# Edge stage of a graph layer: summing 512 message columns in one matmul and 8 denominator columns in a second, read in place, instead of two matmuls of 260 columns over a packed copy

## The chip, the core and the metric

The kernel runs on one core of one Trainium2 chip. The metric is the device time of one execution in microseconds; the time before is the median of three runs.

## The reference

One layer over 6250 nodes with 512 features and 100,000 edges (`src`, `dst`, sorted by `dst`). What bears on the change is the edge part of the graph attention:

```python
e = el[src] + er[dst]                       # one score per edge and head, 8 heads
e = where(e >= 0, e, 0.2 * e)
exp_e = exp(e - segment_max(e, dst)[dst])
denom = segment_sum(exp_e, dst)             # 8 numbers per node
msg = feat_v[src] * (exp_e / denom[dst])    # 512 numbers per edge: 8 heads of 64
rst = segment_sum(msg, dst)
x = x + rst + linear_attention(xn)          # then a mixture of 8 experts on top
```

The kernel sums the unnormalised messages and the denominators per node and divides later.

## The kernel before

Everything runs in stages on one core, and each engine has its own program; they meet at semaphores.

1. Scores, projections (the value rows go to the table `v_table` in HBM), the linear attention, the expansion of the destination scores and a segmented maximum. These fill the span up to the edge stage. At their end `e_el` holds `exp_e` for all edge tiles, 8 numbers per edge: tile k lies at columns 8k to 8k+7 of `e_el_flat`, one edge per partition.
2. **The edge stage**, the one that is changed. There are 832 steps (`ST`), each for one pair of an edge tile (128 edges) and a node tile (128 nodes). Three tables in SBUF say for step t which edge tile it is (`k_tab`), and whether it ends a node tile and which (`turn_tab`).
   - GpSimd (`values`) issues one indirect DMA per step, which gathers 128 rows of 512 floats from `v_table` into one of 16 slots of `vg` (`U = 16`). Every eighth step it first copies eight columns of row numbers into `idx`. It may reuse a slot once the VectorE has multiplied it sixteen steps before.
   - VectorE (`step`) builds, for every four steps (`V = 4`), the one-hot matrices `hot` (edge to node, L995). Per step it waits until the matmul of four steps before is done, copies the 8 values of the edge tile behind the message columns (`pv[:, b, D:D + H]`, L1001), waits for the gather, and writes the products into `pv[:, b, 0:D]` (L1003). `pv` has four slots of 520 columns. For every four steps its sequencer reads four entries of `k_tab` into registers (`looked_up`, L325).
   - TensorE (`step`) waits for the product and sums the 128 edges into nodes: two f32 matmuls of 260 columns (`HALF`) into `bank[0]` and `bank[1]` (L1302). Each stands in the trace as two MATMULs and two weight loads of the same `hot` matrix. Every four steps its sequencer reads four entries of `turn_tab` (L325). Where a step ends a node tile, two empty matmuls close the sums (L1291), ScalarE copies both banks into `fin` (L615) and stores 260 KB to `agg` (L618), and two more empty matmuls open the next sums. That happens 49 times.
3. The expert stage, tile by tile, begins when all steps are summed and stored. SP reads `agg` back.

The order within an engine is that of the program; nothing is planned at run time except the branch on the end of a node tile.

Of the kernel before, what the change touches and what calls it, by code (L numbers as in the profile page):

```python
# [20 lines left out]
ACT = mybir.ActivationFunctionType  # L21
AX = mybir.AxisListType
ENGINE = mybir.EngineType

P = 128
N, D, E = 6250, 512, 100000
H, HF = 8, 64
# [7 lines left out]
ET = CH * CJ  # L35
# [9 lines left out]
HALF = (D + H) // 2  # L45
V = 4
# [34 lines left out]
def wait_past(eng, sem, t, lag):  # L81

    if not isinstance(t, int) or t >= lag:
        eng.wait_ge(sem, t + (1 - lag))
# [7 lines left out]
def later(t, lag):  # L92

    return not isinstance(t, int) or t >= lag


def gps_layer(nc, x, src_cols, dst_cols, dst_rows, w_src, b_src, w_dst, b_dst, w_val, b_val, attn_l,
# [7 lines left out]
    def rows(dram, t):  # L105
        return dram[bass.ds(t * P, P), :]

    with ExitStack() as ctx:
        def sb(name, shape, dt=F32):
            return ctx.enter_context(nc.sbuf_tensor(name, shape, dt))  # L110

        def sem(name):
            return ctx.enter_context(nc.semaphore(name))
# [6 lines left out]
        zeros = sb("zeros", [1, D], BF16)  # L120
# [6 lines left out]
        k_tab = sb("k_tab", [1, ST], U16)  # L127
# [39 lines left out]
        def at(off, *shape, dt=None):  # L167
            n = int(np.prod(shape))
            assert off + n <= ARENA, (off, shape)
            v = arena[:, off:off + n]  # L170
            if dt is not None:
                v = v.bitcast(dt)
            if len(shape) == 2:
                v = v.rearrange("p (a b) -> p a b", a=shape[0])
            elif len(shape) == 3:
                v = v.rearrange("p (a b c) -> p a b c", a=shape[0], b=shape[1])
            return v
# [7 lines left out]
        o = ph_a  # L185
# [26 lines left out]
        o = 0  # L212
# [20 lines left out]

        o = 0
        vg = at(o, U, D); o += U * D
        pv = at(o, V, D + H); o += V * (D + H)
        hot = at(o, 2, V, P); o += 2 * V * P
        fin = at(o, 2, D + H); o += 2 * (D + H)
        assert o <= 2 * CL
# [4 lines left out]
        o = rows_at  # L244
# [16 lines left out]
        o = ph_a + (ET + NT) * H + 12 * P  # L261
# [25 lines left out]
        e_el_flat = e_el.rearrange("p k h -> p (k h)")  # L287

        bank = [ctx.enter_context(nc.psum_tensor(f"bank{i}", [P, D], F32)) for i in range(7)]
# [4 lines left out]
        def s(name):  # L294
            if name not in sems:
                sems[name] = sem(name)
            return sems[name]
# [25 lines left out]
        def looked_up(engine, table, t, n, top):  # L323

            return nc.values_load_multi_w_load_instructions(  # L325
                table[0:1, bass.ds(t, n)], engines=(engine,), min_val=0, max_val=top,
                skip_runtime_bounds_check_because="the tables count edge tiles and node tiles, whatever dst holds")[1]
# [166 lines left out]
        def _(act):  # L494
# [115 lines left out]
            def finish(t, slot, r):  # L610
                act.wait_ge(s("tile_sum"), t + 1)
                if later(t, 2):
                    act.wait_ge(s(f"fin_st{slot}"), r * 16)
                for i in range(2):
                    last = act.activation(fin[:, slot, i * HALF:(i + 1) * HALF], bank[i][:, 0:HALF], ACT.Copy)  # L615
                last.then_inc(s("tile_out"), 1)
                act.wait_ge(s("tile_out"), t + 1)
                act.dma_start(rows(agg, t), fin[:, slot, :]).then_inc(s(f"fin_st{slot}"), 16)  # L618
            turns(act, finish)


# [47 lines left out]
        def _(dve):  # L669
# [167 lines left out]
            for j in range(KC):  # L837
                for i in range(2):
                    b = (2 * j + i) % 4
                    dve.tensor_copy(kvt_diag[i * HF:(i + 1) * HF, j, b * HD:(b + 1) * HD],  # L840
                                    kvt_acc[i * HF:(i + 1) * HF, j, i * HD:(i + 1) * HD])
            for c in range(2):
                for b in range(4):
                    r_ = slice(b * HD, (b + 1) * HD)
                    last = dve.tensor_scalar(ks_diag[r_, c, r_], ones[r_, r_], ks_acc[r_, c:c + 1], None, ALU.mult)
# [146 lines left out]
            def step(t, j, r):  # L992
                if j % V == 0:
                    wait_past(dve, s("step_mm"), t, V + 1)
                    dve.tensor_tensor(hot[:, j // V % 2], col_no[:].unsqueeze(1).broadcast_to([P, V, P]),  # L995
                                      dst_local[:, bass.ds(t, V)].unsqueeze(2).broadcast_to([P, V, P]), ALU.is_equal)
                if j % V == 0:
                    places[:] = looked_up(ENGINE.DVE, k_tab, t, V, ET - 1)
                k, b = places[j % V], j % V
                wait_past(dve, s("step_mm"), t, V)  # L1000
                dve.tensor_copy(pv[:, b, D:D + H], e_el_flat[:, bass.ds(k * H, H)])  # L1001
                dve.wait_ge(gathered[j], (r + 1) * 16)
                dve.tensor_tensor(pv[:, b, 0:D].rearrange("p (h f) -> p h f", h=H),  # L1003
                                  vg[:, j, :].rearrange("p (h f) -> p h f", h=H),
                                  e_el_flat[:, bass.ds(k * H, H)].unsqueeze(2).broadcast_to([P, H, HF]),
                                  ALU.mult).then_inc(s("step_pv"), 1)
            turns(dve, step, ST, U)


# [112 lines left out]
        def _(pe):  # L1122
            def product(dst, pairs, opened=True, closed=True):

                n = len(pairs)
                for i, (a, b) in enumerate(pairs):
                    last = pe.matmul(dst, a, b, start=(opened and i == 0), stop=(closed and i == n - 1))  # L1127
                return last
# [14 lines left out]
            for i in range(2):  # L1143
                last = product(bank[4 + i][:, 0:ST // 2], [(ones[0:NT - 1, :], s_cnt[0:NT - 1, i * (ST // 2):(i + 1) * (ST // 2)])])
            last.then_inc(s("tab_mm"), 1)
            pe.wait_ge(s("weights_in"), WEIGHT_DMAS * 16)
            for c in range(KC):
                for j in range(8):
                    last = product(bank[c][:, j * HF:(j + 1) * HF], [(s_wqt[:, j, c * P:(c + 1) * P], r_diag)])
# [66 lines left out]
            for c in range(2):  # L1216
                last = product(bank[c][:], [(kvt_diag[:, j, :], wo[:, j, :]) for j in (2 * c, 2 * c + 1)])
# [42 lines left out]
            for g in range(-(-CJ // 4)):  # L1260
                if g >= 4:
                    pe.wait_ge(s("tp_el_out"), g - 3)
                for i in range(min(4, CJ - 4 * g)):
                    last = pe.transpose(bank[g % 4][:, i * P:(i + 1) * P], e_el_flat[:, (4 * g + i) * P:(4 * g + i + 1) * P], ident[:])
# [3 lines left out]
            for i in range(3):  # L1268
                last = pe.transpose(bank[5][0:1, i * P:(i + 1) * P], edge_first[:, i:i + 1], ident[:])
# [10 lines left out]
            for g in range(-(-CJ // 4)):  # L1280
                if g >= 4:
                    pe.wait_ge(s("tp_m_out"), g - 3)
                for i in range(min(4, CJ - 4 * g)):
                    last = pe.transpose(bank[g % 4][:, i * P:(i + 1) * P], t_el[:, (4 * g + i) * P:(4 * g + i + 1) * P], ident[:])
# [2 lines left out]


            def empty(opened, closed):
                for i in range(2):  # L1290
                    last = pe.matmul(bank[i][:, 0:HALF], zeros[0:1, 0:P], zeros[0:1, 0:HALF], start=opened, stop=closed)  # L1291
                return last

            ends = []

            def step(t, j, r):
                if j % V == 0:
                    ends[:] = looked_up(ENGINE.PE, turn_tab, t, V, NT)
                turn = ends[j % V]
                pe.wait_ge(s("step_pv"), t + 1)  # L1300
                for i in range(2):
                    last = pe.matmul(bank[i][:, 0:HALF], hot[:, j // V % 2, j % V, :], pv[:, j % V, i * HALF:(i + 1) * HALF],  # L1302
                                     start=False, stop=False)
                last.then_inc(s("step_mm"), 1)
                with pe.If(turn):
                    empty(False, True).then_inc(s("tile_sum"), 1)
                    pe.wait_ge(s("tile_out"), turn)
                    empty(True, False)
            empty(True, False)
            turns(pe, step, ST, U)  # L1310
            empty(False, True)

# [107 lines left out]
```

## Time and profile before

| | |
|---|---|
| median of three runs | 4143.2 us (4142.48 to 4150.17) |
| the profiled execution, first to last instruction | 4147.6 us (the profile gives no time outside this span) |
| stretch 0 to 1599.2 us | all that precedes the edge stage |
| stretch 1599.2 to 2885.9 us | the edge stage, 1286.7 us |
| stretch 2885.9 to 4147.6 us | the expert stage |
| TensorE clock, mean | 0.892 of full speed |

The profiled execution is 4.4 us, or 0.1%, above the median of the runs. An engine's busy time leaves out its sequencer's work: waits, branches, and the reading of table entries into registers. Matmul spans overlap, so that start-to-start distances say more of the rate than durations. The chip issues weight loads (PEld) ahead of running matmuls.

### The profile page before, as it was taken

The numbers are of one execution on the slowest core, as the hardware profiler recorded it, in microseconds if no ns is written. First come the engines' busy times: TensorE is split into PE (matmuls) and PEld (weight loads), VectorE is DVE, ScalarE is ACT, GpSimd is POOL, SyncE is SP. The second block draws the span as 40 slices with busy tenths as digits, with TensorE's granted clock in tenths as the row PEclk, the third lists the DMA queues.
The fourth block names the chain that finished last, engine by engine and source line by source line (L and its number), as shares of the span: only waits on it lengthen the run. The fifth ranks groups of instructions, "written<-read, shape, count | busy, mean of one in ns | idle before, by whom it ended". The sixth has DMA issues, their size and how long they took to land.

```text
span 4147.6 us, 57624 instructions
## 1 busy us (share of the span) xinstructions
PE 3339.3 (81%) x15076; PEld 2539.2 (61%) x15077; DVE 2128.9 (51%) x4609; ACT 953.3 (23%) x2844; POOL 1858.5 (45%) x2032
## 2 busy tenths in 40 slices
PE   6888888867555524777777877776999999999999
PEld 6876777643344423444454555554888888888887
DVE  5522222237655576656556666666544444444444
ACT  1223222221255531000000000001333333333332
POOL 2477777777772004777777777775000000000000
PEclk9988888879755557999999999998999999999999
DMA  4311111125500005666666666665000001010000
GB/s 146 79 41 38 41 41 38 40 51 149 110 5 1 0 0 180 166 175 176 171 181 180 182 186 187 188 186 168 29 31 31 31 31 33 31 36 31 31 31 18
DMA packets 173537, 359.56 MB, mean 87 GB/s; under 512 B 52880, under 2 KB 56976, under 8 KB 173376
## 3 DMA queue, kind: packets, MB, share of 16 engines
q0 software_dynamic: 91648, 221.42, 20.7%
q1 hardware_dynamic: 72256, 119.95, 9.4%
q10 hardware_dynamic: 9600, 17.78, 1.2%
q8 instruction: 17, 0.28, 0.0%
q14 instruction: 16, 0.13, 0.0%
HBM read 307.24 MB, written 51.78 MB: 87 GB/s over the span
## 4 chain that ended last, share of the span: by engine, by line
PE 49%; issue 18%; POOL 13%; DMA 8%; DVE 6%; ACT 2%; ACTq 2%; POOLq 1%; SPq 1%; DVEq 0%
PE bank L1127 42%; POOL arena L479 12%; DMA arena<-v_table,idx 5%; PE bank L1132 4%; DMA x_mix<-arena 3%; ACTq L325 2%; PE bank_b L1249 1%; PE bank L1249 1%; DVE arena L1003 1%; POOL idx L475 1%; ACT ends_step L544 1%; PE bank L1302 0%; SPq L368 0%; DMA arena<-in_dst_cols 0%; DVE arena L792 0%
## 5 line engine op out<-in xcount | busy, mean ns | idle before, releaser
L1302 PE MATMUL bank<-arena 128*128 128x260 f32 x3328 | 953.8, 425 | 285.8 <-DVE arena L1003 271.7
L479 POOL DMA_INDIRECT arena<-v_table,idx x832 | 913.1, 1097 | 320.6 <-issue 211.1
L1302 PEld LDWEIGHTS bank<-arena 128*128 128x128 f32 x3328 | 625.7, 203 | 605.4 <-DVE arena L1003 509.1
L458 POOL DMA_INDIRECT got_el<-el_table,idx_el x784 | 777.2, 991 | 271.1 <-issue 235.5
L1003 DVE TENSOR_TENSOR arena<-arena 128x512 f32<-128x512 f32 x832 | 575.4, 692 | 440.4 <-DMA arena<-v_table,idx 439.6
L488 POOL TENSOR_SCALAR inv<-ag 128x1 f32<-128x1 f32 x49 | 10.9, 223 | 1182.5 <-DVE ag L1037 1182.5
L1132 PE MATMUL bank<-ident,arena 128*128 128x128 f32 x1470 | 254.1, 298 | 140.4 <-issue 57.8
L1127 PE MATMUL bank<-arena 128*128 128x64 f32 (+4 forms) x1248 | 283.0, 375 | 61.3 <-DVE arena L854 52.0
L1132 PEld LDWEIGHTS bank<-ident,arena 128*128 128x128 f32 x1470 | 201.0, 157 | 203.7 <-issue 145.6
L1127 PE MATMUL bank<-w_hi,xt_hi 128*128 128x512 f32 x784 | 324.9, 414 | 0.0
L615 ACT ACTIVATE arena<-bank 128x260 f32<-128x260 f32 x98 | 32.6, 384 | 1254.0 <-PE bank L1291 1254.0
L1127 PE MATMUL bank<-w_hi,ht_hi 128*128 128x512 f32 x784 | 316.1, 403 | 2.8 <-DVE ht_lo L1079 2.8
L1079 DVE TENSOR_TENSOR ht_lo<-bank,ht_hi 128x512 fp32r<-128x512 f32 x196 | 135.2, 690 | 340.1 <-ACT ht_hi L650 339.9
L1127 PE MATMUL bank<-w_hi,ht_lo 128*128 128x512 f32 x784 | 307.9, 393 | 0.0
L1127 PE MATMUL bank<-w_lo,xt_hi 128*128 128x512 f32 x784 | 307.5, 392 | 0.0
L1127 PE MATMUL bank<-w_lo,ht_hi 128*128 128x512 f32 x784 | 307.0, 392 | 0.0
L1127 PE MATMUL bank<-w_hi,xt_lo 128*128 128x512 f32 x784 | 305.1, 389 | 0.0
L1127 PEld LDWEIGHTS bank<-arena 128*128 128x128 f32 x1248 | 224.7, 253 | 123.0 <-issue 78.3
L1127 PE MATMUL bank<-er_parts,arena 128*128 x832 | 120.7, 199 | 138.1 <-issue 138.0
L650 ACT ACTIVATE ht_hi<-bank 128x512 fp32r<-128x512 f32 x196 | 117.3, 599 | 447.8 <-PE bank L1132 447.8
L1127 PEld LDWEIGHTS bank<-er_parts,arena 128*128 128x128 bf16 x832 | 86.5, 104 | 189.4 <-issue 165.0
L475 POOL COPY idx<-ends_step 128x8 int32 (+1 forms) x104 | 46.2, 445 | 324.6 <-ACT arena L607 324.2
(228 smaller groups left out, 5078.2 us busy)
## 6 DMA issues: line engine op xcount, KB each, us to landing
arena<-in_x SPq DMA_DIRECT2D x147, 256.0 KB, 2.8
arena<-v_table,idx POOLq DMA_INDIRECT x832, 3.8
agg<-arena ACTq DMA_DIRECT2D x49, 260.0 KB, 3.7
arena<-agg SPq DMA_DIRECT2D x49, 260.0 KB, 2.7
got_el<-el_table,idx_el POOLq DMA_INDIRECT x784
v_table<-arena SPq DMA_DIRECT2D x49, 256.0 KB, 2.1
x_mix<-arena SPq DMA_DIRECT2D x49, 256.0 KB, 2.9
arena<-x_mix SPq DMA_DIRECT2D x49, 256.0 KB, 2.8
```

Source lines behind the costliest of these rows:

```text
L325: return nc.values_load_multi_w_load_instructions(table[0:1, bass.ds(t, n)], engines=(engine,), min_val=0, max_val=top, skip_runtime_bound ...
L458: pool.indirect_dma_start(got_el[:, slot, c, :], None, el_table, bass.IndirectOffsetOnAxis(ap=idx_el[:, slot, c:c + 1], axis=0))\
L475: pool.tensor_copy(idx[:, j:j + 8], ends_step[:, 0, bass.ds(t, 8)]).then_inc(s("step_idx"), 1)
L479: pool.indirect_dma_start(vg[:, j, :], None, v_table, bass.IndirectOffsetOnAxis(ap=idx[:, j:j + 1], axis=0))\
L544: last = act.activation(ends_step[:, :, bass.ds(t * U + i, 1)], ends_of[:, :, bass.ds(k, 1)], ACT.Copy)
L650: act.activation(ht_hi[:, q % 2, :], bank[4][:], ACT.Copy).then_inc(s("ex_hhi"), 1)
L1003: dve.tensor_tensor(pv[:, b, 0:D].rearrange("p (h f) -> p h f", h=H), vg[:, j, :].rearrange("p (h f) -> p h f", h=H), e_el_flat[:, bass.ds ...
L1079: dve.tensor_tensor(ht_lo[:, q % 2, :], bank[4][:], ht_hi[:, q % 2, :].bitcast(F32), ALU.subtract)\
L1127: last = pe.matmul(dst, a, b, start=(opened and i == 0), stop=(closed and i == n - 1))
L1132: last = pe.transpose(dst[:, c * P:(c + 1) * P], src[:, c * P:(c + 1) * P], ident[:])
L1249: last = pe.transpose(turned_hot[slot][:, i * P:(i + 1) * P], hot_b[:, slot, i, :], ident_b[:])
L1302: last = pe.matmul(bank[i][:, 0:HALF], hot[:, j // V % 2, j % V, :], pv[:, j % V, i * HALF:(i + 1) * HALF], start=False, stop=False)
```

## The change

The eight denominator columns are no longer copied behind the products. `pv` shrinks to four slots of 512 columns, the VectorE's copy (L1001) is gone, and its wait for the matmul of four steps before stands directly ahead of the wait for the gather. TensorE reads the eight columns in place from `e_el_flat`, for which its sequencer now reads `k_tab` too, four more entries every four steps. The first matmul of a step has 8 columns into `bank[1]`, the second 512 columns into `bank[0]` and carries the semaphore. The empty matmuls and ScalarE's copies follow the same division, 512 and 8.

```diff
-        pv = at(o, V, D + H); o += V * (D + H)
+        pv = at(o, V, D); o += V * D
...
-                for i in range(2):
-                    last = act.activation(fin[:, slot, i * HALF:(i + 1) * HALF], bank[i][:, 0:HALF], ACT.Copy)
-                last.then_inc(s("tile_out"), 1)
+                act.activation(fin[:, slot, 0:D], bank[0][:], ACT.Copy)
+                act.activation(fin[:, slot, D:D + H], bank[1][:, 0:H], ACT.Copy).then_inc(s("tile_out"), 1)
...
                 wait_past(dve, s("step_mm"), t, V)
-                dve.tensor_copy(pv[:, b, D:D + H], e_el_flat[:, bass.ds(k * H, H)])
                 dve.wait_ge(gathered[j], (r + 1) * 16)
...
             def empty(opened, closed):
-                for i in range(2):
-                    last = pe.matmul(bank[i][:, 0:HALF], zeros[0:1, 0:P], zeros[0:1, 0:HALF], start=opened, stop=closed)
-                return last
-
-            ends = []
+                pe.matmul(bank[0][:], zeros[0:1, 0:P], zeros[0:1, 0:D], start=opened, stop=closed)
+                return pe.matmul(bank[1][:, 0:H], zeros[0:1, 0:P], zeros[0:1, 0:H], start=opened, stop=closed)
+
+            ends, tiles = [], []
 
             def step(t, j, r):
                 if j % V == 0:
                     ends[:] = looked_up(ENGINE.PE, turn_tab, t, V, NT)
-                turn = ends[j % V]
+                    tiles[:] = looked_up(ENGINE.PE, k_tab, t, V, ET - 1)
+                turn, k = ends[j % V], tiles[j % V]
                 pe.wait_ge(s("step_pv"), t + 1)
-                for i in range(2):
-                    last = pe.matmul(bank[i][:, 0:HALF], hot[:, j // V % 2, j % V, :], pv[:, j % V, i * HALF:(i + 1) * HALF],
-                                     start=False, stop=False)
-                last.then_inc(s("step_mm"), 1)
+                pe.matmul(bank[1][:, 0:H], hot[:, j // V % 2, j % V, :], e_el_flat[:, bass.ds(k * H, H)], start=False, stop=False)
+                pe.matmul(bank[0][:], hot[:, j // V % 2, j % V, :], pv[:, j % V, :], start=False, stop=False)\
+                    .then_inc(s("step_mm"), 1)
                 with pe.If(turn):
```

## Rows read from the trace of the kernel before

**Rows 1.** The three stretches; busy us of each engine, clock, DMA share, GB/s.

```profile
1599.20:2885.90 1286.70, 987.10 (x3523) 636.34 (x3523) 777.79 (x1872) 32.61 (x98) 959.25 (x936) 0.94 0.65 186
```

**Rows 2.** The page's groups of the whole span: busy, mean ns, idle before, releaser.

```profile
L1302 PE MATMUL bank<-arena 128*128 128x260 f32 x3328 | 953.8, 425 | 285.8 <-DVE arena L1003 271.7
L479 POOL DMA_INDIRECT arena<-v_table,idx x832 | 913.1, 1097 | 320.6 <-issue 211.1
...
L1003 DVE TENSOR_TENSOR arena<-arena 128x512 f32<-128x512 f32 x832 | 575.4, 692 | 440.4 <-DMA arena<-v_table,idx 439.6
...
L475 POOL COPY idx<-ends_step 128x8 int32 (+1 forms) x104 | 46.2, 445 | 324.6 <-ACT arena L607 324.2
```

**Rows 3.** Who waited for whom, 1700 to 2850 us: total, times, longest.

```profile
DVE arena L1003 <- DMA arena<-v_table,idx: 391.0, 575, 2.3
...
DVE arena L1001 <- PE bank L1302: 30.8, 50, 1.4
POOL arena L479 <- DVE arena L1003: 29.1, 60, 2.0
```

**Rows 4.** Timeline, two gathers while VectorE is idle.

```profile
1604.14 0.95 POOL L479 DMA_INDIRECT arena<-v_table,idx  x1 [0.31 <-issue]
1605.40 0.95 POOL L479 DMA_INDIRECT arena<-v_table,idx  x1 [0.30 <-issue]
```

**Rows 5.** Timeline, 2848 to 2852 us: gathers beside multiplications.

```profile
2847.93 0.69 DVE L1003 TENSOR_TENSOR arena<-arena 128x512 f32<-128x512 f32 x1 [0.76 <-DMA arena<-v_table,idx]
2848.37 1.07 POOL L479 DMA_INDIRECT arena<-v_table,idx  x1 [0.30 <-issue]
2848.54 0.17 DVE L1001 COPY arena<-arena 128x8 f32 x1
...
2850.93 0.69 DVE L1003 TENSOR_TENSOR arena<-arena 128x512 f32<-128x512 f32 x1 [0.80 <-DMA arena<-v_table,idx]
2851.17 1.27 POOL L479 DMA_INDIRECT arena<-v_table,idx  x1 [0.30 <-issue]
```

**Rows 6.** Timeline, 2428 to 2430 us: a gather beside the copy alone.

```profile
2428.92 0.95 POOL L479 DMA_INDIRECT arena<-v_table,idx  x1 [0.31 <-issue]
2429.02 0.17 DVE L1001 COPY arena<-arena 128x8 f32 x1 [0.62 <-PE bank L1302]
```

**Rows 7.** Timeline, 2003 us: a multiplication straight behind the copy.

```profile
2003.39 0.16 DVE L1001 COPY arena<-arena 128x8 f32 x1
2003.46 0.68 DVE L1003 TENSOR_TENSOR arena<-arena 128x512 f32<-128x512 f32 x1
```

**Rows 8.** Line L325, 2000 to 2040 us, each engine's table reads: ns min/median/max.

```profile
L325 PEldq TENSOR_LOAD <-turn_tab x7: 983/987/1511, 1998.8 to 2035.1; - x7
```

**Rows 9.** Timeline: one step's matmuls alone, and two steps' in a row.

```profile
2012.01 1.15 PE L1302 MATMUL bank<-arena 128*128 128x260 f32 x4 [1.26 <-DVE arena L1003]
...
2869.49 2.02 PE L1302 MATMUL bank<-arena 128*128 128x260 f32 x8
```

**Rows 10.** Timeline, 3006 us, TensorE: matmuls of 16 columns (expert stage).

```profile
3006.55 0.26 PE L1127 MATMUL bank<-wr_r,xt_lo 128*128 128x16 f32 x1
3006.66 0.26 PE L1127 MATMUL bank<-wr_r,xt_hi 128*128 128x16 f32 x1
```

**Rows 11.** Timeline, 123 us, the same shape in plain f32 of the score stage.

```profile
122.70 1.73 PE L1127 MATMUL bank<-arena 128*128 128x16 f32 x8
```

**Rows 12.** Timeline, 2868 us: the end of a node tile.

```profile
2868.02 0.39 PE L1291 MATMUL bank<-zeros 1*128 1x260 bf16 x2
...
2868.45 0.67 ACT L615 ACTIVATE arena<-bank 128x260 f32<-128x260 f32 x2 [13.01 <-PE bank L1291]
2869.16 0.11 PEld L1291 LDWEIGHTS bank<-zeros 1*128 1x128 bf16 x2 [1.04 <-ACT arena L615]
```

**Rows 13.** Line L479, 1700 to 2850 us: us from issue to landing.

```profile
DMA to landing us min/median/max: 3.3/3.8/5.5
```

**Rows 14.** The page's groups: ScalarE reading 512 columns of a bank (expert stage).

```profile
L650 ACT ACTIVATE ht_hi<-bank 128x512 fp32r<-128x512 f32 x196 | 117.3, 599 | 447.8 <-PE bank L1132 447.8
```

## Prediction

> **What bounds the kernel now.** I looked first at how the span falls into stages. The edge stage takes 1286.7 of 4147.6 us [rows 1], and the change touches nothing outside it. Within it no engine looks full at first: TensorE is busy for 987 us, GpSimd for 959, VectorE for 778. So the busy shares don't decide, and I went to the groups of instructions. GpSimd's gathers are busy for 913.1 us, the idle time straight ahead of them is 320.6, and the 104 copies of row numbers take 46.2 [rows 2]. The sum is 1279.9 us, all but 7 of the stage. The idle time is not waiting for another engine: two gathers beside an idle VectorE also stand 0.30 us apart, put down to "issue" [rows 4]. The list of waits has 60 waits of GpSimd for the multiplication, 29.1 us in all [rows 3], 0.49 each; part of that is the same fixed gap under another name. GpSimd thus issues gathers without a break, one per 1279.9 / 832 = 1.538 us, and this is the bound. The other two engines wait. VectorE's multiplication waited for a landing 575 times, 391 us in all, and for TensorE 50 times, 30.8 us in all [rows 3]; TensorE sat idle for 271.7 us for want of a product [rows 2]. The slack between GpSimd and the others is the sixteen slots of `vg`: a landing takes 3.8 us [rows 13], 2.5 periods, so VectorE may fall some 12 steps behind before GpSimd has to wait.
>
> **How GpSimd's own duration depends on VectorE.** A gather takes 0.95 us alone [rows 4] but 1.097 on average [rows 2]: 0.152 x 832 = 126 us of the stage. The timeline shows why. In one case the multiplication ended 0.25 us after the gather began and the gather took 1.07; in another it ended 0.45 after and the gather took 1.27 [rows 5]. The end is 0.20 later and so is the gather's: it is held up until the running multiplication ends. So VectorE reaches the bound after all, by way of the moments at which it multiplies. The copy that is removed is not in that sum: one ran from 0.10 to 0.27 us of a gather, with no multiplication there, and the gather took 0.95 [rows 6]; in the case at 2848 us a copy began before the hold-up was over, and the law of the multiplication's end still gives the duration [rows 5].
>
> The Trainium skill ("SBUF — State Buffer", section Who interferes with whom) says that an fp32 copy from SBUF to SBUF on VectorE can take both of its port pairs and then locks GpSimd out of writing descriptors for the whole instruction, and supposes that an operation on two tensors does not stall them. This case's trace shows the opposite for both, 0.95 us beside the copy and 1.27 beside the multiplication. By the page, removing 832 copies would free GpSimd; by the rows it frees nothing.
>
> **The change, part by part.**
>
> *VectorE's copy goes.* 832 copies of 0.16 us. Where the multiplication waits for its gather (575 of the 747 in that stretch, 77%), the copy was done before and its removal changes nothing. In the other 23%, about 190 steps, the multiplication starts 0.07 us behind the copy [rows 7] and now starts that much earlier. If a gather is held up by it, that gather is shorter by 0.07. Bounds: nothing, and 190 x 0.07 = 13 us. I take a third, -4 us, since a landing and its multiplication span about three gathers, so that only one in three of these lies on the chain that sets GpSimd's pace. The wait for the matmul of four steps before stays, now with the gather's wait behind it; nothing is moved past a queue.
>
> *TensorE's matmuls.* The columns stay at 520 per step, in four MATMULs as before. Two of 8 columns replace part of the long ones, and under them the next weight load can't hide. Neither an 8-column f32 matmul nor its dynamic read is in the trace; the nearest rows have 16 columns, and start 0.11 us apart at best [rows 10] and 0.21 at worst (1.73 us for eight) [rows 11]. So a step costs 2 x 0.11 = 0.22 us more, at most 0.43, less the few columns that they carry. Alone, a step goes from 1.15 to 1.37 us; in a row, from 0.88 (2.02 less 1.15) to 1.10 [rows 9]. I take the low value, since these rows follow one another at full clock as the edge stage's do. Either way it is under the 1.54 us of GpSimd. Below nothing it can't be: no column is saved.
>
> *TensorE's second table read.* One read of four entries takes 0.99 us of its sequencer, 1.51 at most [rows 8]. The second comes behind the first, 208 times, 206 us in all. It delays the first step of each four by up to 1.0 us (1.5 with the long one). Behind that step are queued the next three, and VectorE waits for them only through the four slots of `pv`. Afterwards TensorE catches up 1.54 - 1.10 = 0.44 us per step. Four steps take 4 x 1.10 = 4.4 us in a row, against 6.15 of GpSimd; the lateness is gone before the next read. Cost on the path: nothing, hidden under GpSimd's gathers. If TensorE could not run its queue while its sequencer reads, four steps would cost 4.4 + 2 x 0.99 = 6.4 us, and the cover would be gone.
>
> *End of a node tile.* Today TensorE is idle for 1.04 us between the two pairs of empty matmuls, while ScalarE's two reads take 0.67 together [rows 12]. A read of 512 columns takes 0.60 [rows 14] and one of 8 starts behind it; 0.6 to 0.8 together, 49 times: -4 to +7 us off the path, taken as nothing because VectorE has slots in hand. The waits of VectorE for TensorE, 50 in that stretch, about as many as node tiles end in it, will grow: I expect 1 to 2 us each in place of 0.6, and they are paid from the 12 steps of slack. Only the last tile is on the path: 0.2 us for its last step and 0.1 for the read, +0.3.
>
> **Sum.** -4 + 0.3 = about -4 us, from the profiled 4147.6 to 4144; from the median of the runs, 4143.2, to 4139.5. I say 4140.
>
> **The rivals.**
>
> *The time stays because GpSimd is the bound* (my forecast, a change within 0.2%, 8.3 us, about what a measurement of this kernel can tell): 4135 to 4151. For it: the sum of 1279.9 us.
>
> *TensorE becomes the bound* (slower). Mechanism: the two table reads are not hidden, four steps take 6.4 us or more, and each node tile adds its 1.04 + 0.39 us. It decides from the point where four steps exceed 6.15 us less the share of a tile's end, 4 x 1.4 / 17 = 0.34, thus 5.8 us. Price: (6.4 - 5.8) x 208 = 125 us, 4268; with partial hiding, 4180. Against it: steps in a row at 0.88 us show that matmuls do run from the queue. Chance 0.08.
>
> *VectorE's lateness makes more gathers meet a multiplication* (slower). After a wait for TensorE it multiplies without pause for some steps, and each gather then meets a running multiplication. Price: 49 tiles x 3 gathers x 0.15 = 22 us, 4165; more if it also happens after each table read. Against it: while VectorE waits, gathers take 0.95, which gives as much back. Chance 0.12.
>
> *Fewer meetings* (faster). Today's 0.152 us per gather is a state in which multiplications end at a bad moment; multiplications that start earlier or more scattered would lower it. A fifth less is 25 us, 4118. Chance 0.13.
>
> *The copy does hold up GpSimd* (faster): then up to 832 x 0.09 us, the part of a copy that outlasts the multiplication (2848.71 less 2848.62) [rows 5], would go for the two thirds of gathers that are held up, 50 us, 4093; for a tenth of them 8 us. Against it: the gather of 0.95 us beside a copy [rows 6]. Chance 0.12. (It is the Trainium skill's rule of SBUF — State Buffer, Who interferes with whom; by that rule this would be the outcome.)
>
> **How the numbers follow.** Mine has 0.55. Faster is 0.13 + 0.12 = 0.25; slower 0.12 + 0.08, 0.20. The range leaves out TensorE as the bound and the extreme of the copy: 4108 to 4172.
>
> **What would show it.** Right: gathers still without a break, 1279 us as a sum within 8; TensorE's steps 1.37 us alone; two table reads in a row on its sequencer; VectorE waiting longer for TensorE and no less for landings; the mean gather within 0.01 us of 1.097. Wrong: GpSimd waiting for the multiplication by more than 40 us, or a mean gather that differs: each 0.01 us of it is 8 us.

## The result and the profile after

The changed kernel is slower: 4172.3 us (median of four runs, 4168.9 to 4181.1) against 4145.0 of before (four runs too, the three of the table among them), a ratio of 1.0071 with a 95% interval of 1.0059 to 1.0083. The profiled executions, 4167.1 and 4147.6 us, differ by 19.5 us.

The edge stage in the table of stretches; its end is later, so the stretch is wider than in [rows 1]:

```profile
1599.20:2900.00 1300.80, 1085.43 (x3503) 538.94 (x3504) 697.56 (x1038) 31.94 (x96) 959.28 (x934) 0.91 0.62 184
```

The page's groups of the changed kernel, which answer to [rows 2]:

```profile
L479 POOL DMA_INDIRECT arena<-v_table,idx x832 | 916.3, 1101 | 320.3 <-issue 197.7
L1300 PE MATMUL bank<-arena 128*128 128x512 f32 x1664 | 996.7, 691 | 0.0
...
L1001 DVE TENSOR_TENSOR arena<-arena 128x512 f32<-128x512 f32 x832 | 574.0, 693 | 605.1 <-DMA arena<-v_table,idx 318.1
```

The waits from 1700 to 2850 us, against [rows 3]:

```profile
DVE arena L1001 <- DMA arena<-v_table,idx: 277.3, 357, 2.0
DVE arena L1001 <- PE bank L1300: 237.0, 259, 5.3
...
POOL arena L479 <- DVE arena L1001: 46.3, 101, 1.6
...
POOL idx L475 <- DVE arena L1001: 11.1, 6, 3.1
```

VectorE now waits for TensorE 259 times, 237 us, where it was 50 times and 31 us. At first sight the gathers are as before, 1.101 us on average against 1.097. But this mean hides two halves. Averaged over the first 600 gathers in the trace it is 1.115 us against 1.097, 11 us in all; over the last 232 it is 1.065 against 1.098, which gives 7.5 us back, and there GpSimd waits ahead of its copy of row numbers instead (last row). Over the whole stage, 1600 to 2890 us, that wait is 12.6 us:

```profile
L475 POOL COPY idx<-ends_step 128x8 int32 (+1 forms) x103 | 44.0, 427 | 13.1 <-DVE arena L1001 12.6
```

The timeline, at the end of the edge stage: the last gather, and SP's first read of `agg`, which opens the expert stage.

```profile
2890.34 1.05 POOL L479 DMA_INDIRECT arena<-v_table,idx  x1 [0.30 <-issue]
...
2908.32 0.35 SPq L401 DMA_DIRECT2D arena<-agg  x1
```

From the last gather to that read it is 18.0 us; in the kernel before it is 9.6 (2878.35 to 2887.95). So the 19.5 us split into +14.2 from the first to the last gather (1292.3 against 1278.1), +8.4 behind the last, -2.2 ahead of the first and -0.9 after. Of the +14.2, 12.7 come in the first 600 gathers (936.6 against 923.9), where the gathers are longer, and only 1.5 in the rest, where shorter gathers give back most of the 12.6 of waiting. These are the parts of one execution; what causes them, and what each cause is worth, the experiments have to say.

What the page hides is in the sequencers. Line L1000 of the changed kernel is the wait for the gather, L1001 the multiplication:

```profile
L1000 DVEq EVENT_SEMAPHORE  x690: 21/21/21, 1701.3 to 2848.2; - x173
```

```profile
L1001 DVE TENSOR_TENSOR arena<-arena x735: 682/692/768, 1699.9 to 2848.1; 128x512 f32<-128x512 f32 x184
L1001 DVEq FUSED_REGOPS  x734: 69/69/75, 1701.4 to 2848.0; - x184
```

In the kernel before, the register instruction that forms the address of the eight factors stood ahead of the copy and held the wait for the matmul of four steps before; the multiplication carried the gather's wait in itself. Without the copy that register instruction stands between the gather's wait and the multiplication. The two instruction streams of the first of the 16 slots say so:

```
before   L1001 ISA
         L1001 COPY arena<-arena 128x8
         L1003 TENSOR_TENSOR arena<-arena 128x512 [waits rows_gathered0]
after    L1001 ISA [waits rows_gathered0]
         L1001 TENSOR_TENSOR arena<-arena 128x512
```

In the other 15 slots there is one instruction more. The register instruction holds the wait for the matmul, and no register instruction or multiplication in these traces holds two waits, so the gather's wait has a semaphore instruction of its own (the L1000 row: 690 of 735 steps). At 2050 us of the changed kernel the trace has this semaphore instruction at 2050.666, the register instruction at 2050.735 and the multiplication at 2050.850: 0.18 us from the first to the last. Where VectorE was idle, the multiplication started 0.02 us behind the gather's landing before, 0.15 in the first slot of the changed kernel and 0.21 in the others. So of the 0.19 us more, some 0.12 are the register instruction and 0.07 the wait that stands alone.

Pairing the k-th gather with the k-th multiplication over all 832 steps, from start to start, the fifth percentile (called the quickest 5% below) is 3.52 us before and 3.70 after, the median 3.80 and 4.10. TensorE has the same: the 8-column matmul comes first and has a register address, so a register instruction takes the product's wait (`L1299 ISA [waits step_pv]`), where before the 260-column matmul carried it. The first weight load, where TensorE was idle, started 52 ns behind the product before; after, it was most often 144 or 68 ns.

How does a later multiplication make a gather longer? In all the traces a held-up gather ends 0.82 us after the end of the VectorE operation that it met (0.81 to 0.84 in nine of ten). Before, 530 of the 832 gathers were held up (took over 0.985 us), by 0.23 us on average. In the changed kernel 496 were, by 0.26 us.

### The profile page after: what moved, and what is told of

It is laid out like the page before. It is cut to its first block, busy times and chain, and to the rows that moved or that the text cites. A ratio compares the mean times of both kernels' runs of the same rounds, so it can differ in the third digit from the quotient of the medians.

```text
span 4167.1 us, 58813 instructions
## 1 busy us (share of the span) xinstructions
PE 3438.5 (83%) x15076; PEld 2442.2 (59%) x15077; DVE 2050.7 (49%) x3777; ACT 952.5 (23%) x2844; POOL 1858.4 (45%) x2032
## 4 chain that ended last, share of the span: by engine, by line
PE 58%; issue 15%; POOL 8%; DMA 8%; DVE 6%; ACT 2%; ACTq 2%; SPq 1%; POOLq 0%; DVEq 0%
PE bank L1125 42%; PE bank L1300 8%; POOL arena L479 7%; PE bank L1130 4%; DMA arena<-v_table,idx 4%; DMA x_mix<-arena 3%; ACTq L325 2%; PE bank L1299 1%; PE bank_b L1247 1%; PE bank L1247 1%; DVE arena L1001 1%; ACT ends_step L544 1%; SPq L368 0%; DMA arena<-in_dst_cols 0%; DVE arena L791 0%
## 5 line engine op out<-in xcount | busy, mean ns | idle before, releaser
L479 POOL DMA_INDIRECT arena<-v_table,idx x832 | 916.3, 1101 | 320.3 <-issue 197.7
L1300 PE MATMUL bank<-arena 128*128 128x512 f32 x1664 | 996.7, 691 | 0.0
L1001 DVE TENSOR_TENSOR arena<-arena 128x512 f32<-128x512 f32 x832 | 574.0, 693 | 605.1 <-DMA arena<-v_table,idx 318.1
L1299 PEld LDWEIGHTS bank<-arena 128*128 128x128 f32 x1664 | 326.1, 208 | 703.2 <-issue 701.4
L1299 PE MATMUL bank<-arena 128*128 x1664 | 276.4, 239 | 204.4 <-DVE arena L1001 151.9
L614 ACT ACTIVATE arena<-bank 128x512 f32<-128x512 f32 x49 | 29.3, 597 | 1276.6 <-PE bank L1289 1276.6
L1125 PEld LDWEIGHTS bank<-arena 128*128 128x128 f32 x1248 | 224.7, 253 | 124.8 <-issue 77.8
L1300 PEld LDWEIGHTS bank<-arena 128*128 128x128 f32 x1664 | 275.5, 208 | 0.0
```

Of the source, the lines that this page charges most:

```text
L479: pool.indirect_dma_start(vg[:, j, :], None, v_table, bass.IndirectOffsetOnAxis(ap=idx[:, j:j + 1], axis=0))\
L1299: pe.matmul(bank[1][:, 0:H], hot[:, j // V % 2, j % V, :], e_el_flat[:, bass.ds(k * H, H)], start=False, stop=False)
L1300: pe.matmul(bank[0][:], hot[:, j // V % 2, j % V, :], pv[:, j % V, :], start=False, stop=False)\
```

## The experiments

Each was timed against the kernel before on the same chip. The ratios are to the kernel before. The traces show one execution each, and executions of one kernel lie up to 19 us apart, so costs are taken from the ratios and the traces say where to look.

**1. The second table read alone** (`e1`).

```diff
                     ends[:] = looked_up(ENGINE.PE, turn_tab, t, V, NT)
+                    looked_up(ENGINE.PE, k_tab, t, V, ET - 1)
```

> The kernel before, with TensorE's sequencer reading the k table a second time every four steps and not using it. If the second read is the cause: 12 to 27 us slower than before, TensorE idle for about 1.2 us behind every fourth step, VectorE waiting for TensorE 100 us or more in all (31 before), and the last steps draining 3 to 8 us longer after the last gather. If the matmul shape or the missing copy is the cause: within 4 us of before.

Measured 0.9998 (0.9989 to 1.0008). From 1700 to 2850 us VectorE waits for TensorE 30.7 us, as before. The read by itself is hidden.

**2. The copy left out** (`e2`), the columns written once; the kernel leaves out the true denominators.

```diff
-                dve.tensor_copy(pv[:, b, D:D + H], e_el_flat[:, bass.ds(k * H, H)])
```

> The kernel before without the copy per step; the eight denominator columns of each slot are written once and stay, so the denominators are not those of the reference. If the missing copy shifts the multiplications against the gathers and causes the longer hold-up (mean gather 1.119 us in the first 300 steps against 1.097): 8 to 12 us slower. If the cause is the second read or the matmul shape: 0 to 4 us faster.

Measured 1.0044 (1.0030 to 1.0057), 18 us slower (more than the 8 to 12 expected) although VectorE does less and TensorE's part is untouched. Its groups, 1600 to 2890 us:

```profile
L479 POOL DMA_INDIRECT arena<-v_table,idx x819 | 926.2, 1131 | 314.9 <-issue 209.7 <-POOL idx L475 81.1 <-DVE arena L1004 24.0
L1004 DVE TENSOR_TENSOR arena<-arena 128x512 f32<-128x512 f32 x819 | 565.8, 693 | 607.4 <-DMA arena<-v_table,idx 560.7 <-PE bank L1303 32.6 <-issue 12.9
```

The mean gather is 0.033 us longer than before: 583 of them are held up, by 0.26 us. The quickest 5% of the multiplications start 3.73 us behind their gather's start, and 0.21 us behind the landing where VectorE was idle. The result had made the missing copy a suspect but not said how; this trace, read by its sequencer rows, gave the theory of the wait's place.

**3. The matmul shape alone** (`e3`): 8 and 512 columns everywhere, the copy kept into a tile of its own.

```diff
+                dve.tensor_copy(pden[:, b, :], e_el_flat[:, bass.ds(k * H, H)])
...
-                pe.matmul(bank[1][:, 0:H], hot[:, j // V % 2, j % V, :], e_el_flat[:, bass.ds(k * H, H)], start=False, stop=False)
+                pe.matmul(bank[1][:, 0:H], hot[:, j // V % 2, j % V, :], pden[:, j % V, :], start=False, stop=False)
```

> The matmuls of the changed kernel (8 and 512 columns, empty ones and ScalarE's copies too), but VectorE still copies the eight columns, into a small tile of their own, and TensorE reads them there without a second table read. If the unhidden weight loads (0.2 us per step) are the cause: 10 to 27 us slower than before. If the second read is the cause: 0 to 6 us slower, mostly in the drain after the last gather.

Measured 0.9999 (0.9989 to 1.0008). The longer step is hidden. VectorE's waits for TensorE are 41 us here. Here the address is fixed, and the first weight load is 52 to 54 ns behind the product, as before.

**4. The reads spread** (`e4`), two entries of each table every two steps, on the changed kernel.

> The changed kernel, with TensorE reading both tables two entries at a time, every two steps, in place of four every four steps. If the two long reads in a row are the cause: 15 to 27 us faster than the changed kernel, thus near before, since a stall of about 1.2 us comes in each two steps and hides behind one running matmul pair. If the matmul shape or the missing copy is the cause: as the changed kernel, within 5 us of 4172.

Measured 1.0075 (1.0061 to 1.0088), no gain over the changed kernel. VectorE's waits for TensorE fell from 237 to 135 us, and the time did not. Its trace shows what came in their place:

```profile
L479 POOL DMA_INDIRECT arena<-v_table,idx x829 | 922.3, 1113 | 319.8 <-issue 206.6 <-POOL idx L475 74.1 <-DVE arena L1001 39.1
L475 POOL COPY idx<-ends_step 128x8 int32 (+1 forms) x103 | 45.2, 439 | 4.6 <-DVE arena L1001 4.2
```

The first 600 gathers took 937.5 us, as in the changed kernel (936.6). Over the stage GpSimd waited 4.2 us ahead of its copies in place of 12.6, but the mean gather rose from 1.101 to 1.113 us, 9 us in all, and from the last gather to the read of `agg` it was 24.0 us in place of 18.0. So this run does not show that TensorE's lateness is free; it shows that fewer waits of VectorE alone win nothing. A read of two entries takes 0.52 us, so the sum of the reads stays the same.

**5. The copy left out, but an instruction with the same address ahead of the wait** (`e5`). This kernel leaves out the true denominators too.

```diff
                 wait_past(dve, s("step_mm"), t, V)
+                dve.tensor_copy(pden[0:1, b, :], e_el_flat[0:1, bass.ds(k * H, H)])
                 dve.wait_ge(gathered[j], (r + 1) * 16)
```

> The kernel without the copy per step (denominator columns written once, so the denominators are not those of the reference), but with a copy of one partition by 8 columns from the same register address ahead of the gather's wait, into a spare tile. Theory of the wait's place: the multiplication starts 0.18 us later behind the landing when its instruction doesn't carry the gather's wait itself; with any instruction ahead that forms the address, it does again, so: as before, within 4 us, and the 5% quickest multiplications 3.52 us behind the gather's issue and not 3.73. Rival, the copy's data or its time on VectorE matter: as the kernel without the copy, 18 us slower than before, or in between.

Measured 1.0004 (0.9995 to 1.0013): as before. The gather's wait is on the multiplication again, 0.02 us from landing to start, the quickest 5% start at 3.54 us, and the mean gather is 1.101 (540 held up, by 0.24 us):

```profile
L480 POOL DMA_INDIRECT arena<-v_table,idx x832 | 916.2, 1101 | 320.3 <-issue 211.6 <-POOL idx L476 76.7 <-DVE arena L1006 32.0
```

**6. The same on the changed kernel** (`e6`).

> The changed kernel with that same copy of one partition by 8 columns ahead of the gather's wait, into a spare tile. Theory of the wait's place with TensorE's lateness as the smaller rest: 15 to 22 us faster than the changed kernel, thus 4 to 12 us slower than before, the rest in the drain after the last gather (18 us against 9.6). If the wait's place is everything: within 4 us of before. If TensorE's two loads together with the longer step are everything: as the changed kernel, 27 us slower than before.

Measured 1.0031 (1.0020 to 1.0042): 0.40% of the 0.71% is gone. The drain behind the last gather is 17.9 us, as in the changed kernel. The two profiled executions, 4164.4 and 4167.1 us, differ by far less than the medians, since one is the slowest of its kernel's runs and the other the fastest; the 0.40% rests on the timings. But the 600th gather comes 923.2 us behind the first, where it was 923.9 before and 936.6 in the changed kernel: the loss of the first part is gone, and the rest, 7 us by the trace, is behind it.

**7. The copy put behind the wait** (`e7`), in the kernel before.

```diff
-                dve.tensor_copy(pv[:, b, D:D + H], e_el_flat[:, bass.ds(k * H, H)])
                 dve.wait_ge(gathered[j], (r + 1) * 16)
+                dve.tensor_copy(pv[:, b, D:D + H], e_el_flat[:, bass.ds(k * H, H)])
```

> The kernel before with the copy of 128 by 8 behind the wait for the gather in place of ahead of it, all else as before. Nothing is removed; the landing is now answered by a register instruction, the copy and then the multiplication. Theory of the wait's place: the multiplication 0.25 us later behind the landing, 20 to 40 us slower. Rival, that VectorE's total work or TensorE's side is what counts: within 5 us of before.

Measured 1.0064 (1.0051 to 1.0077), with exactly the work of before. The quickest 5% start at 3.79 us, 0.26 later, and the gathers grow further:

```profile
L479 POOL DMA_INDIRECT arena<-v_table,idx x817 | 928.7, 1137 | 314.8 <-issue 206.8 <-POOL idx L475 78.3 <-DVE arena L1003 29.7
```

0.20 us later cost 0.44% (experiment 2), 0.26 cost 0.64%; the two intervals overlap slightly.

**8 and 11. The 512-column matmul first**, beside the small copy (`e8`) and alone on the changed kernel (`e11`).

```diff
-                pe.matmul(bank[1][:, 0:H], ..., e_el_flat[:, bass.ds(k * H, H)], ...)
-                pe.matmul(bank[0][:], ..., pv[:, j % V, :], ...).then_inc(s("step_mm"), 1)
+                pe.matmul(bank[0][:], ..., pv[:, j % V, :], ...)
+                pe.matmul(bank[1][:, 0:H], ..., e_el_flat[:, bass.ds(k * H, H)], ...).then_inc(s("step_mm"), 1)
```

> The changed kernel with the copy of one partition, and with TensorE's matmul of 512 columns, whose address is fixed, ahead of the one of 8 columns. TensorE's weight load then carries the product's wait itself. Theory: its start behind the product falls from 0.2 to 0.05 us, which shortens TensorE's lateness only: 0 to 5 us faster than the same without the swap. If TensorE's side counts for nothing: the same as without the swap.

> The changed kernel with the 512-column matmul ahead of the 8-column one and nothing else. It completes the square of the two places at which a wait moved. If they add up: 10 to 12 us faster than the changed kernel (the swap gave 11 us beside the small copy), thus 15 to 20 us slower than before. If the swap only helps once the multiplication is early: within 4 us of the changed kernel.

Measured 1.0005 (0.9996 to 1.0014) and 1.0049 (1.0035 to 1.0063). With the changed kernel and experiment 6 this is a square:

| ratio to before | 8 columns first | 512 columns first |
|---|---|---|
| no instruction ahead of the gather's wait | 1.0071 | 1.0049 |
| small copy ahead of it | 1.0031 | 1.0005 |

The small copy is worth 0.40 and 0.44%, the swap 0.22 and 0.26: within the intervals the two add up, and together they leave nothing. The swap's 11 us beside the small copy were more than the 0 to 5 that I had expected. How TensorE's 0.09 us gets to be worth that much is only partly seen: without the swap GpSimd waited 9.4 us ahead of its copies of row numbers, with it 1.9, and the first to the last gather took 1284.7 and 1275.4 us. Nor is it shown that the wait's place alone does it, for the swap changes the order of the matmuls too, and no run has the 8 columns first with an address formed ahead. What the traces show is that steps in a row start 1.08 us apart in either order, and that the first weight load behind the product is at 52 ns again.

A lower clock of TensorE doesn't explain the loss: from 1600 to 2880 us the granted clock was 0.94 before and 0.91 in the changed kernel, and 0.92 in experiments 3 and 8, which are level with before.

**9, 10 and 12. The two inputs of VectorE.** If a gather is held up by a multiplication only because both its inputs lie in SBUF, moving the small one to PSUM should free GpSimd. Experiment 9 copies the factors there:

```diff
+            def e_ps(half, i):
+                return bank[5][:, (half * V + i) * H:(half * V + i + 1) * H]
...
                     places[:] = looked_up(ENGINE.DVE, k_tab, t, V, ET - 1)
+                    for i in range(V):
+                        last = dve.tensor_copy(e_ps(j // V % 2, i), e_el_flat[:, bass.ds(places[i] * H, H)])
+                    last.then_inc(s("e_copied"), 1)
...
-                                  e_el_flat[:, bass.ds(k * H, H)].unsqueeze(2).broadcast_to([P, H, HF]),
+                                  e_ps(j // V % 2, b).unsqueeze(2).broadcast_to([P, H, HF]),
```

The copy into `pv` reads `e_ps` too. Experiment 10 also copies `col_no` to `bank[4]` once and builds the one-hot matrices from there. Experiment 12 does both in the changed kernel with the 512 columns first.

> The kernel before, with the 8 factors of each step copied by VectorE into PSUM (four small copies every four steps), and the multiplication and the copy into pv reading them there; the multiplication has one input in SBUF in place of two. If the gathers are held up because the multiplication reads two inputs from SBUF: the mean gather falls from 1.10 to 0.97 to 1.00 us (the one-hot build still has two SBUF inputs), 70 to 110 us faster than before, unless VectorE or TensorE becomes the bound. If any VectorE operation of that length holds them up: gathers as before, within 10 us of before.

> As the kernel with the factors in PSUM, and the column numbers that the one-hot build compares with lie in PSUM too. If the two SBUF inputs are the cause: the mean gather within 0.02 us of 0.95, GpSimd's period 1.37 us, and up to 140 us faster than before; 100 or less if TensorE, at 0.88 us per step plus table reads and node tile ends, can't follow. If they aren't: within 10 us of before.

> The changed kernel (8 and 512 columns, denominators read in place, second table read) with the 512-column matmul first, and with the factors and the column numbers in PSUM; the multiplication then has no register address and carries the gather's wait. GpSimd is no longer the cover: if TensorE's longer step and second read cost what they should (4.3 us and more per four steps against 5.5 of GpSimd, plus 2.2 us per node tile), 10 to 60 us slower than the kernel before with both in PSUM. If not: within 5 us of it.

Measured 0.9719 (0.9706 to 0.9732), 0.9667 (0.9654 to 0.9680) and 0.9799 (0.9785 to 0.9812): 4022.7, 4000.1 and 4052.2 us against 4137.6 of before in the same series. Experiment 9 won 115 us, a little more than the 70 to 110 expected. The gathers of 9, 10 and 12, 1600 to 2890 us:

```profile
L479 POOL DMA_INDIRECT arena<-v_table,idx x832 | 811.8, 976 | 321.1 <-issue 174.7 <-DVE arena L1011 132.1 <-POOL idx L475 14.4
```

```profile
L479 POOL DMA_INDIRECT arena<-v_table,idx x832 | 788.9, 948 | 322.1 <-issue 163.2 <-DVE arena L1013 139.7 <-POOL idx L475 19.2
```

```profile
L479 POOL DMA_INDIRECT arena<-v_table,idx x828 | 785.1, 948 | 319.1 <-issue 175.3 <-DVE arena L1011 96.7 <-POOL idx L475 47.2
L475 POOL COPY idx<-ends_step 128x8 int32 (+1 forms) x103 | 20.2, 196 | 48.3 <-DVE arena L1011 48.0
```

In experiment 10 the hold-up is gone, all gathers take 0.95 us, and the copies of row numbers fell from 445 to 199 ns. The timeline shows a gather right beside a multiplication and beside four copies:

```profile
2000.82 0.94 POOL L479 DMA_INDIRECT arena<-v_table,idx  x1 [0.30 <-issue]
2000.84 0.69 DVE L1013 TENSOR_TENSOR arena<-arena,bank 128x512 f32<-128x512 f32 x1 [0.48 <-DMA arena<-v_table,idx]
...
2003.33 0.95 POOL L479 DMA_INDIRECT arena<-v_table,idx  x1 [0.30 <-issue]
2003.51 0.59 DVE L1005 COPY bank<-arena 128x8 f32 x4
```

Experiment 12 has the same gathers and is 52 us slower than 10. There GpSimd waits 48 us ahead of its copies of row numbers for VectorE, and VectorE, from 1700 to 2850 us, 211 us for TensorE. On a GpSimd that issues every 1.36 us (experiment 10), TensorE's longer step and second read are no longer covered. This is in the main the change's own cost; it was hidden only because the gathers were slow.

The waits are not all where they were, though, as I had expected them to be. The multiplication has a fixed address, but it now holds the wait for the matmul, and so the gather's wait still has its own instruction ahead:

```profile
L1010 DVEq EVENT_SEMAPHORE  x659: 21/21/21, 1701.4 to 2699.4; - x165
```

From landing to multiplication it is 0.09 us where VectorE was idle, against 0.02 in experiment 10. What this 0.07 us is worth among the 52 was not tested apart.

## Why the prediction was wrong

**What bounds the kernel** was right: GpSimd's gathers, and VectorE's moments decide how long they are. The 0.152 us of hold-up per gather was real; experiment 10 took it away and won 3.3%, 137 us, where the estimate was 126 and the shorter copies of row numbers are 26 more. (The 0.152 is 1.097 less the shortest gather, 0.945; by the 0.95 that the rows show it would be 0.147 and 122 us.)

**The step that failed** is "VectorE's copy goes": "its removal changes nothing. [...] The wait for the matmul of four steps before stays, now with the gather's wait behind it; nothing is moved past a queue." I costed the copy as work and the waits as nothing. But the copy was also what let the multiplication carry the gather's wait by itself, since the address was formed and the matmul waited for ahead of it. Without it each landing is answered 0.19 us later. Shown by experiments 2, 5 and 7: the same delay without the rest of the change, the delay undone with the copy's data still missing, and the delay with all of the work. The sign of the term was wrong: -4 us predicted, +18 measured. That a later answer costs time by way of the gathers' hold-up fits all three traces (583, 540 and 597 gathers held up, by 0.26, 0.24 and 0.26 us, against 530 by 0.23).

**The second miss** is the same on TensorE, "TensorE's matmuls [...] four MATMULs as before": the weight load that begins a step now stands behind a register instruction. Putting the other matmul first won 9 to 11 us in the square; that all of it is this wait is argued, not shown. The 8-column pair itself cost nothing here (experiment 3), and neither did the second read (experiment 1). The steps in a row start 1.08 us apart, as reckoned:

```profile
2057.24 1.10 PE L1300 MATMUL bank<-arena 128*128 128x512 f32 x2
...
2058.32 1.10 PE L1300 MATMUL bank<-arena 128*128 128x512 f32 x2
```

**The cover** was overstated. I gave VectorE twelve steps of slack, from the sixteen slots of `vg`. The copy of row numbers may only overwrite what the multiplication nine steps before has used, so it is about eight. I also spread the 49 ends of node tiles evenly, 17 steps apart. In the trace they are 72 us apart at first and 15 to 16 us, some ten steps, from 2600 us on. There the multiplications were 6 to 8 steps behind the gathers on average and 11 at most, and GpSimd did wait, 12.6 us in all. The waits of VectorE for TensorE, expected at 1 to 2 us for 50 times, came to 237 us, because the read and the longer step together leave TensorE late (alone they gave 31 and 41 us). The drain grew by 8.4 us behind the last gather, foreseen as 0.3. Yet of all this little was paid: experiment 8, with the same read, the same step and a drain of 17.8 us, is level with before. From its first to its last gather it takes 2.7 us less, and another 3.9 us lie ahead of the first gather and behind the read of `agg`, where the kernels don't differ; so up to some 5 us, within the interval, may be paid.

**The rivals.** TensorE did not become the bound of the stage; but from some 2530 us on it set VectorE's pace (155 us of waits for it, 6 for landings) and cost GpSimd 12.6 us of waiting, of which shorter gathers gave 7.5 back. VectorE's lateness as I described it was not the mechanism: gathers were to be longer where VectorE had waited for TensorE, and over the last 232, where it waited most, they were shorter, 1.065 us; experiment 4 cut the waits by 100 us and won nothing. The copy does not hold up GpSimd: leaving it out made the gathers longer, and in experiment 10 gathers ran beside copies in 0.95 us. A gather is held up when a two-input operation runs 0.125 us behind its start (0.945 less 0.82); without one, at most three gathers in any trace took over 0.99 us. In the trace before, 355 held-up gathers met a copy that ran on for 0.08 us behind the end of the multiplication, and still ended 0.82 us after the multiplication and not after the copy. And in all the traces together 17 gathers have a copy at that moment and no multiplication or one-hot build beside them (most of these copies write PSUM); none took more than 0.949 us. That the upper end of the range, 4172, comes within a microsecond of the 4172.3 measured is chance: none of the rivals that the range was drawn around is what happened.

**The chip's port rule.** The page "SBUF — State Buffer" of the Trainium skill, section Who interferes with whom, also says that a VectorE instruction with two SBUF inputs contends with a GpSimd instruction that reads SBUF. By that rule the traces agree: 1.097 us per gather with two, 0.948 with one. Its inference that descriptor generation is spared is not borne out.

## What to carry to other kernels

Before taking out a cheap instruction, see which semaphores and which register address the next one will now have to take: an instruction whose address is formed at run time may lose its own wait to a register instruction, and one that has two things to wait for needs a separate wait ahead. On a path from a landing to the next issue the 0.19 us of the two counted for 0.4%. Let another instruction form the address and take the first wait, or put the instruction with the fixed address first. And where GpSimd gathers and VectorE multiplies, a factor in PSUM is worth more than any of that: 2.8% here, 3.3% with the one-hot build.

## What the runs showed of the hardware

- An indirect DMA on GpSimd (a gather of 128 rows) is held up by a VectorE operation of 512 columns with two inputs in SBUF and ends 0.82 us after it; with one of the inputs in PSUM it is not: 1.097 us on average, 0.976 with the multiplication's factor moved, 0.948 and at most 0.982 with both moved. A plain f32 copy of 8 columns from SBUF to SBUF or PSUM doesn't hold it up, 0.95 us.
- From a gather's landing to VectorE's multiplication: 0.02 us when the multiplication carries the wait, 0.09 with the wait in an instruction of its own, 0.15 with a register instruction that carries it, 0.21 with both. No register instruction or multiplication in these traces holds two waits. On TensorE, from the product to the first weight load, 0.05 us without and most often 0.14 or 0.07 with a register instruction.
- Table reads into TensorE's registers: 0.99 us for four entries, 0.52 for two.
- f32 matmuls of 260 and 260 columns in a row start 0.88 us per pair apart, of 8 and 512 columns 1.08, in either order.
